# Layer inputs normalised on ScalarE, split on GpSimd and turned by transposing transfers

## The edit

Layers 0 to 2: ScalarE now writes the normalised, rectified rows `h` straight from `x` (four instructions of 256 columns per layer). GpSimd computes only the small factors, then splits `h` into float16 parts with a copy and a subtraction over 1,024 columns. The SyncE queue turns each part with one transposing transfer from SBUF to SBUF, which replaces the eight TensorE transposes and four evictions of each layer. The layout of `hT` changes from chunk-major to batch-major. The norm products of layer 0 write 4 columns for each matrix where they wrote 128. The leaky rectifier of layer 2 moves from a VectorE instruction into the ScalarE instruction that adds the two scores. The products of probabilities and values are issued for two units in one step, with four buffers `probsT` where there were two. Of the eight probability copies of a group, ScalarE did six and VectorE two; now each does four. All five step lists are reordered.

```diff
--- before
+++ after
-        xhat0 = sb("xhat0", [P, GB, D])
-        xhat1 = sb("xhat1", [P, GB, D])
-        xhat2 = sb("xhat2", [P, GB, D])
-        h3 = sb("h3", [P, GB, D])
+        h = [sb(f"h{n}", [P, GB, D]) for n in range(4)]
+        h_part = [pair(f"h{n}_part", [P, GB * D]) for n in range(3)]
...
-        hT0, hT1, hT2 = (pair(n, [P, C, COLS]) for n in ("hT0", "hT1", "hT2"))
+        hT = [pair(f"hT{n}", [P, UNITS, N]) for n in range(3)]
...
-        probsT = sb("probsT", [P, 2, HQ, N])
+        probsT = sb("probsT", [P, 4, HQ, N])
...
+            def turn(n, g, part, bank, reads):
+
+                if counts(reads):
+                    sp.wait_ge(bank.sem, reads)
+                sp.wait_ge(part_ready[n][part].sem, part_ready[n][part].at(g, 1))
+                sp.dma_start(hT[n][part][:], h_part[n][part][:], transpose=True).then_inc(turned[n][part], 16)
+
+            @for_group
+            def turn0(g, part):
+                turn(0, g, part, R0.filled, R0.filled.at(g.ahead(-1), 5))
+
...
+                spill_queries(g2, 0)
+                stack_keys(g2, 0)
                 stack_queries(g2, 0)
                 spill_keys(g2, 1)
+                turn0(g0, 0)
+                turn0(g0, 1)
+                turn1(g1, 0)
+                turn1(g1, 1)
+                spill_queries(g2, 1)
+                stack_keys(g2, 1)
+                stack_queries(g2, 1)
+                load(i.ahead(1), 0)
+                turn2(g3, 0)
                 store(g5, 0)
-                stack_keys(g2, 1)
-                spill_queries(g2, 1)
-                load(i.ahead(1), 0)
-                stack_queries(g2, 1)
                 spill_keys(g1, 0)
-                spill_queries(g1, 0)
-                stack_keys(g1, 0)
+                turn2(g3, 1)
 
...
-            def turn(bank, g, k, src, c):
-
-                fill(bank, g, k)
-                for b in range(GB):
-                    last = transpose(bank.tensor[:, b * N:(b + 1) * N], src[:, b, c * P:(c + 1) * P], ident[:])
-                last.then_inc(bank.filled.sem, 1)
...
-            def project_T(bank, g, k, w, hT, m):
+            def project_T(bank, g, k, w, n, m):
 
                 fill(bank, g, k)
-                last = product(bank.tensor[:], lambda i, c: w[i][:, c, m * P:(m + 1) * P], lambda j, c: hT[j][:, c, :])
+                last = product(bank.tensor[:], lambda i, c: w[i][:, c, m * P:(m + 1) * P],
+                               lambda j, c: hT[n][j][:].rearrange("p (b c) n -> p c b n", c=C)[:, c])
                 last.then_inc(bank.filled.sem, 1)
 
-            def project(bank, g, k, hT, w, half):
+            def turned_rows(n):
+                return lambda i, c, b: hT[n][i][:, b * C + c, :]
+
+            def project(bank, g, k, rows_of, w, half):
 
                 fill(bank, g, k)
                 for n, b in enumerate((2 * half, 2 * half + 1)):
-                    last = product(bank.tensor[:, n * D:(n + 1) * D], lambda i, c: hT[i][:, c, b * N:(b + 1) * N],
+                    last = product(bank.tensor[:, n * D:(n + 1) * D], lambda i, c: rows_of(i, c, b),
                                    lambda j, c: w[j][:, c, :])
                 last.then_inc(bank.filled.sem, 1)
 
...
             def layer0(g, step):
                 if step < 2:
-                    pe.wait_ge(xhat0_ready.sem, xhat0_ready.at(g, GB))
-                    turn(R0, g, step, xhat0, step)
-                elif step < 4:
-                    project_T(R0, g, step, A0, hT0, step - 2)
...
-                        last = mm(R0.tensor[:, s], relsq[:, s], ones[:], start=True, stop=True)
+                        last = mm(R0.tensor[:, b * GB:(b + 1) * GB], relsq[:, s], ones[:, 0:GB], start=True, stop=True)
...
-            def weigh_values(g, u):
-                m, b = divmod(u, GB)
-                if b == 0:
-                    fill(PV, g, m)
-                pe.wait_ge(PT.drained.sem, PT.drained.at(g, u + 1))
-                if u == 0:
+            def weigh_values(g, pair_):
+
+                units = (2 * pair_, 2 * pair_ + 1)
+                if units[0] % GB == 0:
+                    fill(PV, g, units[0] // GB)
+                pe.wait_ge(PT.drained.sem, PT.drained.at(g, units[-1] + 1))
+                if pair_ == 0:
                     for n in range(2):
-                        pe.wait_ge(R1[n].drained.sem, R1[n].drained.at(g, 4))
-                for h in range(HQ):
-                    last = mm(PV.tensor[h * HD:(h + 1) * HD, b * N:(b + 1) * N],
-                              v1[g.parity][:, b, m * P + h * HD:m * P + (h + 1) * HD], probsT[:, u % 2, h, :],
-                              start=True, stop=True, tile_position=(0, h * HD))
+                        pe.wait_ge(R1[n].drained.sem, R1[n].drained.at(g, 3))
+                for u in units:
+                    m, b = divmod(u, GB)
+                    for h in range(HQ):
+                        last = mm(PV.tensor[h * HD:(h + 1) * HD, b * N:(b + 1) * N],
+                                  v1[g.parity][:, b, m * P + h * HD:m * P + (h + 1) * HD], probsT[:, u % 4, h, :],
+                                  start=True, stop=True, tile_position=(0, h * HD))
                 if b == GB - 1:
                     last.then_inc(PV.filled.sem, 1)
...
+            def normalise(n, g, x):
+
+                act.wait_ge(ln_small[n].sem, ln_small[n].at(g, 4))
+                for b in range(GB):
+                    activation(h[n][:, b, :], x[:, b, :], ACT.Relu, bias=shift[n][:, b:b + 1],
+                               scale=rstd[n][:, b:b + 1]).then_inc(h_ready[n].sem, 1)
+
+            def split_before(n, g):
+
+                if counts(part_ready[n][1].at(g, 0)):
+                    act.wait_ge(part_ready[n][1].sem, part_ready[n][1].at(g, 0))
+
+            def normalise0(g):
+                split_before(0, g)
+                normalise(0, g, x0[g.parity])
+
+            @for_group
+            def norm0(g, _):
+                if not g.first():
+                    normalise0(g)
+
...
-                    high_out(R0, g, k, hT0[0][:, k, :], hT0_high, ACT.Relu)
...
-                        last = activation(e_sum[:, b, :], R2.tensor[:, b * N:(b + 1) * N], ACT.Identity,
-                                          bias=s_true[:, b, 0:1])
+                        last = activation(e_leaky[:, b, :], R2.tensor[:, b * N:(b + 1) * N], ACT.Prelu,
+                                          bias=s_true[:, b, 0:1], alpha=ALPHA)
...
-            def low_out(bank, g, k, parts, c, ready):
-
-                dve.wait_ge(ready.sem, ready.at(g, c + 1))
-                v.scalar_tensor_tensor(parts[1][:, c, :], bank.tensor[:], 0.0, parts[0][:, c, :],
-                                       ALU.max, ALU.subtract).then_inc(bank.drained.sem, 1)
...
-                    v.scalar_tensor_tensor(e_leaky[:], e_sum[:], ALPHA, e_sum[:], ALU.mult, ALU.max)\
-                        .then_inc(leaky_ready.sem, 1)
...
-            def normalise(n, g, dst, src, ready):
-                small(n, g)
-                for b in range(GB):
-                    p.tensor_scalar(dst[:, b, :], src[:, b, :], negmean[n][:, b:b + 1], rstd[n][:, b:b + 1],
-                                    ALU.add, ALU.mult).then_inc(ready.sem, 1)
-
-            def normalise0(g):
-
-                if counts(R0.filled.at(g.ahead(-1), 2)):
-                    pool.wait_ge(R0.filled.sem, R0.filled.at(g.ahead(-1), 2))
-                normalise(0, g, xhat0, x0[g.parity], xhat0_ready)
+                p.tensor_tensor(shift[n][:], negmean[n][:], rstd[n][:], ALU.mult).then_inc(ln_small[n].sem, 1)
+
+            def split(n, g, part):
+
+                if part == 0:
+                    pool.wait_ge(h_ready[n].sem, h_ready[n].at(g, GB))
+                else:
+                    pool.wait_ge(part_ready[n][0].sem, part_ready[n][0].at(g, 1))
+                if counts(g.times(16)):
+                    pool.wait_ge(turned[n][part], g.times(16))
+                rows_ = h[n][:].rearrange("p b d -> p (b d)")
+                if part == 0:
+                    p.tensor_copy(h_part[n][0][:], rows_).then_inc(part_ready[n][0].sem, 1)
+                else:
+                    p.tensor_tensor(h_part[n][1][:], rows_, h_part[n][0][:], ALU.subtract)\
+                        .then_inc(part_ready[n][1].sem, 1)
+
```

More of the change, by code:

```diff
@@ L251, in build @@
         PV = bank("PV", C)
-        R1 = [bank(f"R1{n}", 4) for n in range(2)]
-        R0 = bank("R0", 10)
-        R2 = bank("R2", 12)
+        R1 = [bank(f"R1{n}", 3) for n in range(2)]
+        R0 = bank("R0", 8)
+        R2 = bank("R2", 10)
         first_weights_loaded = sem("first_weights_loaded")
@@ L266, in build @@
         mv_done = [counter(f"mv_done{n}", GB) for n in range(4)]
-        ln_small = [counter(f"ln_small{n}", 4 if n == 3 else 3) for n in range(4)]
-        xhat0_ready = counter("xhat0_ready", GB)
-        hT0_high = counter("hT0_high", C)
+        ln_small = [counter(f"ln_small{n}", 4) for n in range(4)]
```

(160 more changed lines are left out.)

324 lines of the change are left out of this document (125 added, 199 removed).

## The computation

```python
h = jnp.maximum(_layernorm(x), 0.0)
# layer 0: adjacency-gated scores, each row divided by its norm
q, k, v = h @ Wq.T, h @ Wk.T, h @ Wv.T
rel = adj.T[None] * einsum('bnd,bmd->bnm', q, k)
x = x + einsum('bnm,bmd->bnd', rel / norm(rel, axis=2), v)
h = jnp.maximum(_layernorm(x), 0.0)
# layer 1: attention, 8 heads of 32, masked by adj, with biases
scores = q @ k.T / sqrt(32) + (1 - adj) * -1e9
x = x + (softmax(scores) @ v) @ Wo + bo
h = jnp.maximum(_layernorm(x), 0.0)
# layer 2: h2 = h @ W; e = leaky_relu(s1[:, :, None] + s2[:, None, :], 0.2) * adj
x = x + elu(softmax(e) @ h2 + beta * h2)
h = jnp.maximum(_layernorm(x), 0.0)
# layer 3: A = adj @ h, C = adj @ h + b[:, None]
x = x + max(relu(A[:, :, None, :] + (C - A)[:, :, :, None]), axis=-1)
```

## Where the time went without the edit

| | |
|---|---|
| time, median of 3 runs | 1399.07 us (1394.84 to 1400.23) |
| profiled execution, its time | 1401.42 us |
| its span in the trace | 1399.6 us |
| TensorE busy, matmuls | 1293.3 us, 92% of the span |
| TensorE busy, weight loads | 924.0 us, 66% |
| VectorE busy | 1177.3 us, 84% |
| ScalarE busy | 1070.1 us, 76% |
| GpSimd busy | 900.4 us, 64% |
| mean granted clock of TensorE | 0.963 of full |

### Profiler output for the unedited kernel

One profiled execution on the slowest core, in us unless ns is written; L12 is line 12 of the kernel. 1 busy time (PEld: TensorE's weight loads), 2 busy tenths in 40 slices (PEclk: granted clock), 3 DMA queues, 4 the chain that ended last, 5 costly groups with the idle time before them and its releaser, 6 DMA issues.

```text
span 1399.6 us, 34715 instructions
## 1 busy us (share of the span) xinstructions
PE 1293.3 (92%) x11029; PEld 924.0 (66%) x11029; DVE 1177.3 (84%) x4880; ACT 1070.1 (76%) x3545; POOL 900.4 (64%) x1355
## 2 busy tenths in 40 slices
PE   3689999999999999999999999999999999998653
PEld 2356777777777777777777777777777777765421
DVE  3457899999999999999999999999999999987542
ACT  3147888888888888888888888888888888887622
POOL 1236687666776777767667677776767777864521
PEclk9699999999999999999999999999999999999965
DMA  3033233223332333322332233322333233322000
GB/s 103 16 91 99 85 106 106 77 76 107 107 100 76 107 99 107 98 77 85 107 106 91 85 103 103 106 87 78 95 106 107 81 94 99 92 92 80 27 16 15
DMA packets 111460, 122.24 MB, mean 87 GB/s; under 512 B 10544, under 2 KB 94768, under 8 KB 111280
## 3 DMA queue, kind: packets, MB, share of 16 engines
q1 hardware_dynamic: 111280, 120.04, 28.3%
HBM read 69.67 MB, written 50.33 MB: 86 GB/s over the span
## 4 chain that ended last, share of the span: by engine, by line
PE 83%; issue 4%; DVE 4%; POOL 3%; ACT 3%; DMA 1%; SPq 1%; POOLq 0%; DVEq 0%; ACTq 0%
PE R L466 38%; PE PT L553 8%; PE PV L566 6%; PE R L459 6%; PE O L466 5%; PE S L544 5%; PE R L603 4%; PE R L610 4%; PE R L508 4%; PE R L503 2%; ACT hp L690 1%; PE R L586 1%; PE R L598 1%; POOL probs L1313 1%; POOL xhat L1243 1%
## 5 line engine op out<-in xcount | busy, mean ns | idle before, releaser
L752 ACT ACTIVATE probs<-scores,negmax 128x128 f32<-128x128 f32 x1024 | 395.6, 393 | 6.6 <-DVE negmax L1008 6.6
L1313 POOL TENSOR_TENSOR probs<-probs,rsums 128x512 f32<-128x512 f32 x256 | 277.4, 1089 | 111.4 <-DVE rsums L1018 110.8
L1008 DVE CUSTOM_DVE_ANT_0 scores<-S,mask 128x128 f32<-128x128 f32 x1024 | 234.8, 286 | 10.8 <-PE S L544 6.6
L1243 POOL TENSOR_SCALAR xhat<-x,negmean,rstd 128x256 f32<-128x256 f32 x384 | 232.0, 616 | 10.7
L752 ACT ACTIVATION_READ_ACCUMULATOR probs<-scores,negmax 128x1 f32 x1024 | 197.5, 193 | 0.0
L916 DVE BATCH_NORM_STATS2 stats<-x 128x6 f32<-128x256 f32 x512 | 185.8, 415 | 9.4 <-DMA x<-in_x 5.0
L553 PE MATMUL PT<-ident,probs 128*128 128x128 f32 x1024 | 159.2, 278 | 4.0 <-ACT probsT L690 4.0
L696 ACT ACTIVATE hT_high<-R 128x512 f16<-128x512 f32 x192 | 110.6, 591 | 59.6 <-PE R L459 58.4
L910 DVE SCALAR_TENSOR_TENSOR hT_low<-R,hT_high 128x512 f16<-128x512 f32 x192 | 128.7, 684 | 30.1 <-ACT hT_high L696 26.1
L1303 POOL TENSOR_TENSOR relsq<-relT 128x512 f32<-128x512 f32 x32 | 33.3, 1040 | 184.7 <-DVE relT L949 184.7
L459 PE MATMUL R<-ident,xhat 128*128 128x128 f32 x768 | 122.4, 284 | 20.1 <-DVE hT_low L910 8.2
(11 more groups left out here) (177 smaller groups left out, 3773.4 us busy)
## 6 DMA issues: line engine op xcount, KB each, us to landing
k_stack<-k_spill SPq DMA_DIRECT2D x192, 128.0 KB, 3.1
q_stack<-q_spill SPq DMA_DIRECT2D x192, 128.0 KB, 2.8
x<-in_x SPq DMA_DIRECT2D x32, 512.0 KB, 5.3
k_spill<-k SPq DMA_DIRECT2D x64, 256.0 KB, 2.6
q_spill<-q SPq DMA_DIRECT2D x64, 256.0 KB, 3.1
out<-x SPq DMA_DIRECT2D x32, 512.0 KB, 3.3
x<-in_L_gnn_Wq SPq DMA_DIRECT2D x2, 256.0 KB, 4.8
x<-in_L_gnn_Wk SPq DMA_DIRECT2D x2, 256.0 KB, 5.0
```

Source lines behind the costliest of these rows:

```text
L752: last = activation(probs[:, u % 4, h, :], scores1[:, u % 2, h, :], ACT.Exp, scale=-1.0, bias=negmax[:, u, h:h + 1], accum_out=sums[:, u, ...
L1008: last = v.tensor_tensor_reduce(scores1[:, u % 2, h, :], S.tensor[:, h * N:(h + 1) * N], mask1[:], -1.0, BIG, ALU.add, ALU.min, negmax[:, ...
L1243: p.tensor_scalar(dst[:, b, :], src[:, b, :], negmean[n][:, b:b + 1], rstd[n][:, b:b + 1], ALU.add, ALU.mult).then_inc(ready.sem, 1)
L1313: p.tensor_tensor(probs[:, u % 4, :, :], probs[:, u % 4, :, :], rsums[:, u, :].unsqueeze(2).to_broadcast([P, HQ, N]), ALU.mult)\
```

## Forecast, written ahead of the run

TensorE's instruction stream was taken as the bound, 38.25 us per group. Saving 3.8 us in 32 groups would give 1277 us; with coupling, 2.55 us less per group, 82 us, gives 1317 us, range 1268 to 1392.

## On the chip

Change in run time: -5.3%.

The changed kernel takes 1324.36 us (median of 4 runs, 1321.96 to 1329.5) against 1399.65 us for the kernel before: a ratio of 0.947 with a 95% interval of 0.9442 to 0.9498, or 75 us less. The profiled execution has a span of 1319.9 us (1399.6 before, so the two traces lie 80 us apart and not 75), at a mean granted clock of 0.961 (0.963 before); in the steady stretch both stand at 1.00, the upper level of 2.4 GHz, so the clock has no part in the difference there.

A forecast was written before the change was run, and what follows sets the result against it.

The forecast's parts named there:

- The bound: Mid-run, TensorE's instruction stream sets the time, 304.55 of 306 us busy, so what leaves that stream counts.
- The sum for TensorE: Per group, 24 layer-input transposes leave TensorE, 3.7 us; it would need 34.4 us where a group took 38.25.
- The coupling: Four nearly full engines, three near 34 us per group, take some of the gain; period 35.7 us.
- loss-free change: With nothing lost, 32 groups save 32 x 3.8 = 122 us, giving 1277 us.
- The steady saving and the ends: The period falls by 2.55 us in each of 32 groups, 82 us in all.
- The helpers: Per group, VectorE goes from 35.6 to about 32.2 us, ScalarE from 32.4 to 34.0, GpSimd from 27.4 to about 34.
- The rival: Transposing transfers take say 7 us each, their queue over 40 us per group: about 1450 us; chance of slower 0.16.

## Looking back

### Why the prediction was right, and where two errors met

The main cause of the 75 us: the 24 float32 transposes of layer inputs per group left TensorE, whose instruction stream was the whole period of 39.0 us before. From start to start they took 3.04 us of it. With as many idle transposes added to TensorE again and everything else as changed, the kernel took 1368.17 us instead of 1324.36: 44 of the 75 us hang on them. The other 31 us stay with those transposes in place, and which part of the change gives them was not separated. Nor do the transposes pay by themselves: with six cheap matmuls in their place in the kernel before, 1.09 us left TensorE's period, which fell by only 0.32 us, and the time went from 1399.69 to 1388.65 us. So the gain needs the rest of the change as well; whether that is the lighter VectorE, the new orders or something else, no run tells.

**The bound.** It was said that TensorE's stream makes the period and what leaves it counts. The first half was right: before the change TensorE waited for 0.03 us per period, and making VectorE 19 us lighter in a stretch of 306 us moved the old kernel by only 5 us, none of it in the steady interval. The second half held in part: the 1.09 us freed alone in the kernel before brought 0.32 us, and the 2.72 us put back alone into the changed kernel cost 1.43 us.

**The sum for TensorE.** It was said that 3.7 us of a 38.25 us period leave, by the busy time of the transposes, and that with nothing lost 32 groups save 32 x 3.8 = 122 us. The term was mis-sized: busy time counts the tail of a transpose that already overlaps the next instruction, and by starts they held 3.04 us. The period was mis-sized too: by the output stores it is 39.03 us, as the 306 us hold 7.84 groups and not eight. The steady rate lasts 26 intervals, not 32. Uncounted savings came in: the products of probabilities and values, issued for two units in one step, went from 2.72 to 2.33 us, the four-column norms from 0.95 to 0.86. The stream fell by 3.4 us, from 38.99 to 35.58.

**The coupling.** It was said that nearly full engines would take 1.3 us of each period back. TensorE's waits came to 1.52 us, so the step held in size, but it gave no cause. A little over half is the wait for the keys' bank, 6.5 us in 306; 5.8 us is the wait for layer 2's attention weights, and that is one collision. The four VectorE instructions that make these weights now run while GpSimd multiplies the last residual. They take 2.04 us instead of 1.14, and TensorE waits for them. With that residual cut to 16 of 256 columns the four are back at 1.23 us, the wait for them is gone and the kernel takes 1301.57 us, 23 us less (the cut also takes 0.8 us per period off GpSimd, and no run separates the two); with a bias addition of 1,024 columns beside them they take 3.22 us and the kernel 1362.72 us, 38 us more. The load of ScalarE and VectorE is the rest. A lighter ScalarE alone gave 10 us, since the wait only moved to the keys' bank; a lighter VectorE alone gave 9 us, by a shorter wait for that bank; cutting both and the residual gave 50 us, down to 1274.31 us with 0.39 us of waits per period. That this lies near the 1277 us named for a loss-free change is partly luck: those were 32 times 3.8 us, and here it is 26 times 3.46 us, 90 us, with filling and draining on top.

**The steady saving and the ends.** It was said that the period falls by 2.55 us in 32 groups, 82 us. It fell by 1.96 us in 26 intervals, 51 us. The number came out near the truth by luck: filling and draining, which weren't reckoned, got shorter. By the starts of the layer-3 products, the traces give 11 us in filling and 17.5 us in the last five groups, 8 more than the steady rate explains. With the idle transposes added, 8 and 12 us of these stay, so they don't come from TensorE's stream alone. One part can be seen in the last group of the kernel before: there a transpose no longer hides behind other work, and two rounds of transposes with their two evictions stand one behind another on the chain, 5.1 us in all. The first round, in the view of the chain that ended last (start us, us, what), is

```profile
1353.05 1.10 PE R L459 x4
...
1354.17 0.61 ACT hT_high L696
...
1354.80 0.70 DVE hT_low L910
```

The chain of the changed kernel shows no transpose or transfer of a layer input in its last interval, as far as the view names it; that interval, between layer-3 products, is 34.8 us where it was 40.3, and it stayed at 34.7 us with the idle transposes, for which nothing waits. What shortened the filling stays open.

**The helpers.** ScalarE was to gain 1.6 us per group and gained 1.2 (33.0 to 34.2 us per period of stores); VectorE was to lose 3.4 and lost 2.3, as the held-up weights give 0.9 of it back; GpSimd was put at about 34 us by an upper estimate and came to 30.5, as its conversion takes 1.04 us and not 2.36.

**The rival.** Slow transposing transfers in one queue would have made it about 1450 us. They landed after 3.1 to 3.2 us, and in 306 us TensorE waited for one of them for 0.4 us in all.

### What to carry to other kernels

Where one engine's stream is the period, price what leaves it by the time from start to start and not by busy time, and then ask for each result it waits for which producer is late; relief of a merely full engine gives little while another wait of the same size stands behind it. Before an engine's steps are reordered, look at how long each GpSimd instruction is that will run beside a VectorE instruction with two operands in SBUF: here the exchange of two GpSimd steps was worth 38 us. Count filling and draining apart from the steady part, and by an event whose place in the lists the change leaves alone.

### What the runs showed of the hardware

VectorE's instruction that makes the attention weights reads two inputs from SBUF (128 x 128 float32). It isn't slowed by a rate: where a GpSimd instruction runs beside it, it ends just after that one. With GpSimd idle it takes 0.34 to 0.35 us. Beside GpSimd's multiply-adds with per-row factors, 0.50 us each, it takes 0.57 us, and beside the same over 16 columns, 0.30 us each, 0.37 us. Beside GpSimd's addition of two tensors, 2.35 us, the first of four takes 2.43 us and the next three, alone again, 0.34 us. Over the steady part its end comes 0.13 to 0.15 us behind that of the GpSimd instruction in all of these runs. These are the timelines of the kernel before, the one after, the one with the steps exchanged and the one with the small residual (start us, us for all four):

```profile
635.22 1.14 DVE L1069 SCALAR_TENSOR_TENSOR att2b<-att,rsum,beta_eye 128x128 f32<-128x128 f32 x4
```
```profile
599.46 1.95 POOL L1321 TENSOR_SCALAR x<-x,gain3m 128x256 f32<-128x256 f32 x4
599.50 2.04 DVE L1066 SCALAR_TENSOR_TENSOR att2b<-att,rsum,beta_eye 128x128 f32<-128x128 f32 x4
```
```profile
616.28 2.35 POOL L1283 TENSOR_TENSOR x_bias<-x,bias 128x1024 f32<-128x1024 f32 x1
616.35 3.22 DVE L1066 SCALAR_TENSOR_TENSOR att2b<-att,rsum,beta_eye 128x128 f32<-128x128 f32 x4
```
```profile
626.53 1.23 DVE L1066 SCALAR_TENSOR_TENSOR att2b<-att,rsum,beta_eye 128x128 f32<-128x128 f32 x4
```

The first of the four beside the addition, by itself:

```profile
616.35 2.43 DVE L1066 SCALAR_TENSOR_TENSOR att2b<-att,rsum,beta_eye 128x128 f32<-128x128 f32 x1
```

GpSimd's own instructions hardly slow: the addition takes 2.35 us here and 2.36 elsewhere, the multiply-add 0.50 us beside these instructions and 0.48 to 0.49 us otherwise. The Trainium skill, in GPSIMD Engine Reference, section Key points, says that GpSimd shares its SBUF interfaces with VectorE and that contention meets VectorE instructions with two SBUF inputs; these rows agree. The instruction is the only one of this form that was moved about, so how far this holds for others isn't shown.

The transposing transfers land as fast as plain ones, but keep the DMA engines busier. The page's part 3 gives 28.3% of 16 engines' 1399.6 us for 120.04 MB before, and 51.8% of 16 engines' 1319.9 us for 170.39 MB after. The 192 new transfers of 256 KB thus took about 4,600 us of engine time, 24 us each, where the average 256 KB before took 13.8 us. They show in the page's packets too: 213,296 under 512 B against 10,544 before.
